# Loop over image pairs written out, row loads in 1 KB pieces with twelve buffers, and a reordered end of the image, in a two-layer convolution kernel

**Trace summary.** The page is one execution under the profiler, slowest core; times in us unless marked ns, Lnnn a source line. Parts: engine busy times, 40 slices in busy tenths (PEclk is TensorE's granted clock), DMA queues, the critical chain, the costliest instruction groups (busy, mean ns, idle before and its releaser), DMA issues.

```text
span 2883.9 us, 70514 instructions
## 1 busy us (share of the span) xinstructions
PE 2508.3 (87%) x25832; PEld 1981.3 (69%) x25832; DVE 1879.4 (65%) x3299; ACT 1212.8 (42%) x2129; POOL 739.9 (26%) x1018
## 2 busy tenths in 40 slices
PE   1699897998979899798979989799897998989987
PEld 0368594875848678495876848668495785848776
DVE  2277585766757577475766757577585775757755
ACT  0245262453625345263443525436263452535344
POOL 3514113141311414104151221413204141221410
PEclk9799899999999999899998998899999998999988
DMA  9412605344251532605345161442705335161402
GB/s 267 99 39 71 165 28 137 74 120 116 60 147 43 136 89 75 162 18 146 74 113 124 49 159 39 120 108 65 170 16 140 85 95 141 46 159 44 107 1 60
DMA packets 284766, 281.54 MB, mean 98 GB/s; under 512 B 14948, under 2 KB 277732, under 8 KB 277988
## 3 DMA queue, kind: packets, MB, share of 16 engines
q1 hardware_dynamic: 277248, 201.38, 27.5%
q0 software_dynamic: 5408, 73.67, 10.2%
q10 hardware_dynamic: 1732, 1.54, 0.2%
HBM read 209.42 MB, written 67.11 MB: 96 GB/s over the span
## 4 chain that ended last, share of the span: by engine, by line
PE 73%; DVE 10%; issue 6%; DMA 5%; ACT 3%; POOL 2%; ACTq 1%; DVEq 0%; SPq 0%; POOLq 0%
PE pw L1022 15%; PE pw L1039 13%; PE ps L1009 8%; PE ps L946 8%; PE ps L1064 7%; PE ps L1091 4%; PE ps L952 4%; DMA u<-in_x_dram 3%; DVE s_x L613 2%; PE pw L871 2%; PE pw L931 2%; PE ps L962 2%; PE pw L914 2%; DVE xr L635 2%; PE pw L905 1%
## 5 line engine op out<-in xcount | busy, mean ns | idle before, releaser
L1022 PE MATMUL pw<-fwd,xp 100*128 100x100 f32 x4096 | 569.5, 286 | 12.2 <-DVE s_x L613 7.1
L1022 PEld LDWEIGHTS pw<-fwd,xp 100*128 100x128 f32 x4096 | 533.8, 203 | 25.3 <-ACT xp L768 11.8
L398 POOL TENSOR_TENSOR pairs<-s_x 128x504 f32<-128x504 f32 (+1 forms) x272 | 276.2, 1016 | 1054.9 <-DMA s_x<-in_x_dram 843.7
L613 DVE COPY s_x<-pw 64x400 f32<-64x400 f32 x768 | 440.0, 573 | 150.3 <-PE pw L1022 141.9
L768 ACT COPY xp<-ps 100x512 f32<-100x512 f32 x512 | 297.8, 585 | 316.1 <-PE ps L1009 313.1
L1039 PE MATMUL pw<-wf,s_x 128*128 128x128 f32 x3200 | 400.2, 281 | 29.8 <-DVE s_x L613 29.8
L1039 PEld LDWEIGHTS pw<-wf,s_x 128*128 128x128 f32 x3200 | 376.0, 194 | 33.1 <-ACT s_x L781 28.3
L1009 PE MATMUL ps<-ident,s_x 128*100 128x128 f32 x2048 | 336.2, 293 | 25.1 <-DVE s_x L594 23.6
L796 ACT COPY u<-pw 128x512 f32<-128x512 f32 (+1 forms) x416 | 235.2, 569 | 285.9 <-PE pw L1039 285.9
L561 DVE TENSOR_TENSOR xr<-ps,xr 128x512 f32<-128x512 f32 x256 | 172.6, 683 | 273.1 <-PE ps L962 269.4
L625 DVE TENSOR_TENSOR u<-ps,u 100x512 f16<-100x512 f32 x512 | 313.2, 682 | 50.3 <-ACT u L807 47.4
(11 more groups left out here) (90 smaller groups left out, 2930.5 us busy)
## 6 DMA issues: line engine op xcount, KB each, us to landing
xr<-in_x_dram SPq DMA_DIRECT2D x32, 2048.0 KB, 19.5
out_dram<-xr POOLq DMA_DIRECT2D x64, 1024.0 KB, 12.4
s_x<-in_x_dram SPq DMA_DIRECT2D x496, 128.0 KB, 2.8
xp<-in_x_dram SPq DMA_DIRECT2D x192, 256.0 KB, 3.4
u<-in_x_dram SPq DMA_DIRECT2D x64, 256.0 KB, 3.9
wf<-in_p_w_dram POOLq DMA_DIRECT2D x1, 3200.0 KB, 14.0
xr<-in_q_w_dram POOLq DMA_DIRECT2D x1, 3200.0 KB, 21.4
s_x<-in_x_dram SPq DMA_DIRECT2D x16, 96.0 KB, 2.5
```

Source lines behind the costliest of these rows:

```text
L398: pool.tensor_tensor(two[:, :, 1:W - 1], dst[:, :, 0:W - 2], dst[:, :, 2:W], ALU.add).then_inc(pool_step, 1)
L613: ins = dve.tensor_copy(dst, src[:, v])
L1022: ins = pe.matmul(pw[(m // 2) % 2][:, m % 2, PX * j:PX * j + PX], px[m % 2][0:PX, P * j:P * j + P], fwd[0:PX, :], start=True, stop=True)
```

**Timings so far.**

| | before |
|---|---|
| time, median of 3 (lowest to highest) | 2897.05 us (2883.24 to 2898.36) |
| profiled execution, its own time | 2885.61 us |
| its span | 2883.9 us |
| mean granted TensorE clock | 0.933 of full |
| TensorE matmuls busy | 2508.3 us (87%), 25832 instructions |
| VectorE busy | 1879.4 us (65%) |
| ScalarE busy | 1212.8 us (42%) |
| GpSimd busy | 739.9 us (26%) |
| chain of waits, share of TensorE / VectorE / issue / DMA | 73% / 10% / 6% / 5% |
| DMA packets | 284766, of these 277732 of 512 B to 2 KB or less |
| instruction fetch queues | 3.72 MB and 1.24 MB |

**Reference program.**

```python
# x: (16, 64, 128, 128) f32
# layer 0
g = group_norm(x, groups=32)                 # 2 channels each, eps 1e-5
conv = conv2d(g, w[..., None] repeated to 3x3, pad 1) + conv_b
F = fftn(g, axes=(2, 3))[..., :16, :16]
K = fftn(w2d padded to 128x128)[..., :16, :16]
wave = ifftn(einsum('bcxy,kcxy->bkxy', F, K), s=(128, 128)).real
x = x + wave + conv + bias
# layer 1
g = group_norm(x, groups=32)
tiles = 10x10 windows of g at a step of 8    # 16 x 16 tiles per image
X = 2-D transform of each tile (10x10, complex)
Y = einsum('blixy,oixy->bloxy', X, weight_re + i weight_im)
x = x + real inverse transform of Y, inner 8x8 of each tile
```

**Change tried.**

- The loop on every engine becomes a Python loop: the instructions of all trips are written out.
- `rows_of_channels` loads two adjacent rows of a channel as one 1 KB piece: 64 row pairs times 2 channel groups over the partitions, where before a partition held one row of 512 B. There are twelve buffers, four in `xp` and eight in `u2`; a load into the latter waits for the last inverse of the image before.
- `rows_dft` runs by quarters, with 16 matmuls on 64 partitions of 256 columns each where there were 4 on 128 partitions of 512 columns, and one short matmul ahead of them. It uses the two banks of `pw[0]`.
- The scaled weights `w0s` and `w1s` become one tile `ws` with three blocks.
- `low_part` of the next image stands in front of the results of the last group; the last inverses use four banks; the first four `coefficients` are transposed after the fourth of these inverses; ScalarE evicts all eight coefficient banks.
- TensorE no longer waits for the last results at the end of an image but ahead of the taps.
- Ten matmuls whose result nobody reads (`keep_busy(10)`) stand in front of the tiles of the second layer.

```diff
-            if LAST > 0:
-                with eng.Fori(0, LAST) as it:
-                    for u in range(U):
-                        image(it, u, True)
+            for it in range(LAST):
+                for u in range(U):
+                    image(it, u, True)
...
 rows_of_channels (SyncE)
-                    sp.dma_start(xh[n % 4][:, :, :], x_v[it, u, 4 * n:4 * n + 4, :, :].rearrange("c h w -> h c w")
-                                 ).then_inc(xh_in[n % 4], 16)
+                    if n == 0 and not first:
+                        sp.wait_ge(z_full, upto(it, u, 1))
+                    if n == 4 and not first:
+                        sp.wait_ge(xh_read, upto(it, u, XH_CHUNKS))
+                        if it:
+                            sp.wait_ge(in_full, upto(it, u - 1, IN_ALL))
+                    if n >= XH_BUFS:
+                        sp.wait_ge(xh_read, upto(it, u, XH_CHUNKS, n - XH_BUFS + 1))
+                    sp.dma_start(xh[n % XH_BUFS][:, :, :, :].rearrange("p c v w -> p c (v w)"),
+                                 x_v[it, u, 4 * n:4 * n + 4, :, :].rearrange("(c g) (p v) w -> (g p) c (v w)", g=2, v=2)
+                                 ).then_inc(xh_in[n % XH_BUFS], 16)
...
 bands (GpSimd)
+                if more:
+                    pool.wait_ge(xh_read, upto(it, u + 1, XH_CHUNKS, XH_BUFS))
...
 image (VectorE)
                 transposed(it, u, 1)
+                if more:
+                    for q in range(4):
+                        low_part(it, u + 1, q)
                 for n in range(IN_FILLS):
                     result(it, u, 1, n)
-                    if more and 1 <= n < 5:
-                        low_part(it, u + 1, n - 1)
-                if more:
-                    for n in range(0, 8, 2):
-                        coefficients(it, u + 1, n)
...
 coefficients (ScalarE)
-                for n in range(1, 8, 2):
+                for n in range(8):
                     act.wait_ge(ft_full, upto(it, u, 8, n + 1))
...
 rows_dft (TensorE)
-                pe.matmul(wide[q % 2][32 * gq:32 * gq + 32, :], dft[:, :], xh[n % 4][:, :, :].rearrange("p c w -> p (c w)"),
-                          start=True, stop=True).then_inc(xh_read, 1)
+                if q:
+                    pe.wait_ge(a_done, upto(it, u, 4, q))
+                pe.matmul(pw[0][0:2 * TRUNC, 0, 0:1], dft[:, :], dft[:, 0:1], start=True, stop=True)
+                for par in range(2):
+                    for gq in range(4):
+                        for g in range(2):
+                            ins = pe.matmul(pw[0][32 * gq:32 * gq + 32, g, 0:2 * W],
+                                            dft2[C * g:C * g + C, 2 * TRUNC * par:2 * TRUNC * par + 2 * TRUNC],
+                                            xh[(4 * q + gq) % XH_BUFS][C * g:C * g + C, :, par, :], start=(par == 0), stop=(par == 1))
+                        if par:
+                            ins.then_inc(xh_read, 1)
...
 convolve (TensorE)
-                coefficients(it, u, range(0, FT_FIRST))
+                coefficients(it, u, range(4, 6))
+                if it or u:
+                    pe.wait_ge(in_done, upto(it, u, IN_ALL) - 2)
...
                 taps_of(0)
-                coefficients(it, u, range(FT_FIRST, 8))
-
-                pe.wait_ge(ft_even, upto(it, u, 4, 3))
-                pe.wait_ge(ft_odd, upto(it, u, 4, 3))
+                coefficients(it, u, range(6, 8))
+                if it or u:
+                    pe.wait_ge(in_done, upto(it, u, IN_ALL))
                 taps_of(1)
-                pe.wait_ge(ft_even, upto(it, u, 4, 4))
-                pe.wait_ge(ft_odd, upto(it, u, 4, 4))
+                pe.wait_ge(ft_done, upto(it, u, 8, 8))
                 waves_of(0)
...
 inverse (TensorE)
-                k = grp * IN_FILLS + n
-                if k >= 2:
-                    pe.wait_ge(in_done, upto(it, u, IN_ALL, k - 1))
+                banks = (2, 4)[grp]
+                if n >= banks:
+                    pe.wait_ge(in_done, upto(it, u, IN_ALL, grp * IN_FILLS + n - banks + 1))
...
 image (TensorE)
+                keep_busy(10)
                 pe.wait_ge(weight_done, 4)
                 pixels_and_spectra(it, u, 0, more)
...
                 for n in range(IN_FILLS):
                     inverse(it, u, 1, n)
-                pe.wait_ge(in_done, upto(it, u, IN_ALL, IN_ALL))
-
+                    if more and n == 3:
+                        coefficients(it, u + 1, range(0, 4))
```

More of the change, by code:

```diff
@@ L117, in constants @@
     out["dft"] = np.stack([e.real, e.imag], -1).reshape(H, 2 * TRUNC).astype(f32)
+    out["dft2"] = np.concatenate(2 * [out["dft"].reshape(C, 4 * TRUNC)], 0)
     r = np.zeros((2, K0, TRUNC, 4, 2, 4, TRUNC, 2))
@@ L144, in constants, with conv_preact_kernel @@
     return out
-def conv_preact_kernel(nc, x, p_w, q_w, cw0, cw1, w_mix, conv_b, bias, c_ident, c_ident16, c_gmean, c_fwd,
-                       c_inv, c_dft, c_taps, c_rows, c_cols, out):
+def conv_preact_kernel(nc, x, p_w, q_w, cw, w_mix, conv_b, bias, c_ident, c_ident16, c_gmean, c_fwd,
+                       c_inv, c_dft, c_dft2, c_taps, c_rows, c_cols, out):
     f32, f16 = mybir.dt.float32, mybir.dt.float16
@@ L168, in conv_preact_kernel @@
         xp = sb("xp", [P, 5 * 4 * W])
-        xh = [xp[:, 4 * W * r:4 * W * r + 4 * W].rearrange("p (c w) -> p c w", w=W) for r in (0, 1, 4)]
+        xh = [xp[:, 4 * W * r:4 * W * r + 4 * W].rearrange("p (c v w) -> p c v w", v=2, w=W) for r in (0, 1, 2, 4)]
         px = [xp[:, 4 * W * r:4 * W * r + 4 * W] for r in (2, 3)]
@@ L192, in conv_preact_kernel @@
         ft = u3[:, 0:4096].bitcast(f16).rearrange("p (h o) -> p h o", o=C)
-        u_t = xh[2].rearrange("p q (kx n) -> p q kx n", n=8)
+        u_t = xp[:, 16 * W:20 * W].rearrange("p (q kx n) -> p q kx n", q=4, n=8)
         y_t = xp[:, 0:12 * W].rearrange("p (q n) -> p q n", q=4)
         z_t = px[1][:, 0:4 * C]
-        xh.append(u3[:, 4608:5120].rearrange("p (c w) -> p c w", w=W))
+        xh += [u2[:, 4 * W * r:4 * W * r + 4 * W].rearrange("p (c v w) -> p c v w", v=2, w=W) for r in range(8)]
         ident, ident16 = sb("ident", [P, P]), sb("ident16", [P, P], f16)
         gmean, fwd, inv = sb("gmean", [P, P]), sb("fwd", [P, PX]), sb("inv", [P, 2 * KEPT], f16)
+        dft2 = sb("dft2", [P, 4 * TRUNC])
         dft, taps, rows = sb("dft", [P, 2 * TRUNC]), sb("taps", [P, 2 * K0, P]), sb("rows", [P, 8, H])
         cols = sb("cols", [P, W], f16)
-        w0, w1, wm = sb("w0", [P, P]), sb("w1", [P, P]), sb("wm", [P, 2 * K0 * C])
-        w0s, w1s = sb("w0s", [P, P]), sb("w1s", [P, P])
+        w, ws, wm = sb("w", [P, 3 * C]), sb("ws", [P, 3 * C]), sb("wm", [P, 2 * K0 * C])
         brow, b1 = sb("brow", [1, C]), sb("b1", [1, 1])
@@ L218, in conv_preact_kernel @@
         x_in = [sem(f"x_in{u}") for u in range(U)]
-        xh_in = [sem(f"xh_in{r}") for r in range(4)]
+        xh_in = [sem(f"xh_in{r}") for r in range(12)]
         x_out = [sem(f"x_out{u}") for u in range(U)]
@@ L238, in conv_preact_kernel @@
         ft_full = sem("ft_full")
-        ft_even, ft_odd = sem("ft_even"), sem("ft_odd")
+        ft_done = sem("ft_done")
         conv_full, conv_done = sem("conv_full"), sem("conv_done")
@@ L255, in conv_preact_kernel @@
         XH_CHUNKS = C // 4
+        XH_BUFS = 12
         BANDS = [M_TILE + 1, 3 * M_TILE + 1, 5 * M_TILE + 1, HALF]
-        FT_BANKS = [wide[0], wide[1], wide[2], wide[3], ps[2], ps[3], wide[0], wide[1]]
-        FT_FIRST = 6
         DVE_ROWS = 5
@@ L299, in rows_of_channels @@
                 for n in range(XH_CHUNKS):
[L301 to L309, removed]
-                        sp.wait_ge(z_full, upto(it, u, 1))
-                    sp.dma_start(xh[n % 4][:, :, :], x_v[it, u, 4 * n:4 * n + 4, :, :].rearrange("c h w -> h c w")
-                                 ).then_inc(xh_in[n % 4], 16)
+                    if n == 0 and not first:
+                        sp.wait_ge(z_full, upto(it, u, 1))
+                    if n == 4 and not first:
[7 more added lines that the diff above has]
+                                 ).then_inc(xh_in[n % XH_BUFS], 16)
             def halves(it, u):
@@ L344, in _ @@
             row_pairs(0, 1, False)
[L345 to L352, removed]
+            for it in range(1, TRIPS):
+                for u in range(U):
+                    rows_of_channels(it, u, False)
+                    sp.wait_ge(x_out[u], it * 64)
+                    halves(it, u)
+                    row_pairs(it, u, False)
         DVE_BOXES = 9
@@ L526, in constant_term @@
                 link(scale(it, u, 0))
-                dve.tensor_scalar(w0s[:, :], w0[:, :], sm[0][:, 6:7], None, ALU.mult)
-                dve.tensor_scalar(w1s[:, :], w1[:, :], sm[0][:, 6:7], None, ALU.mult)
+                dve.tensor_scalar(ws[:, :], w[:, :], sm[0][:, 6:7], None, ALU.mult)
                 dve.tensor_scalar(dcs[0:C, :], sm[0][0:C, 8:9], 2.0 * H * W, None, ALU.mult).then_inc(norm_ready, 1)
@@ L548, in low_part @@
```

(63 more changed lines are left out.)

**Estimate beforehand.** TensorE, busy 87% of the span, was taken as the bound. Loop -66, tail -65, loads -60, row transform +13 and fillers -15 gave about -193 us, 2704 us; with a little kept back for late loads, 2718 us, range 2660 to 2785.

**Outcome.** Change in run time: -3.5%.

The changed kernel takes 2790.92 us (median of 4 runs, 2788.60 to 2796.05) where the kernel before takes 2893.42 us beside it: a ratio of 0.9649, with a 95% interval of 0.9602 to 0.9697. That is faster by 102 us; 179 us were forecast (2718 us, range 2660 to 2785), and the time lies above the range.

A forecast was written before the change was run, and what follows sets the result against it.

The forecast's parts named there:

- Twelve buffers: Row loads: TensorE's waits of about 5 us in eight images, and the half clock after them, go: -60 us.
- late loads that stall every image by 5 us: Row loads: with slow row matmuls they give back all, ending at about 2920 us; chance of slower 0.02.
- The loop written out: Trip boundaries: six TensorE gaps of 11.90 us shrink to the ordinary step, about -66 us.
- The tail: First last inverse to first wave matmuls: fewer waits and less half clock save 4.3 us, times 15: -65 us.
- The row transform's 34 short instructions: Row transform: they replace 8 instructions of 1 us and add 0.2 us a quarter: +13 us.
- The feared case: Row transform: 32 small matmuls and weight loads don't overlap, 4 us a quarter; with late loads about 2920 us; slower 0.02.
- Fillers: Before the second layer's tiles: ten matmuls of about 1.3 us fill TensorE's wait and may hold the clock: -15 us.

**Why the prediction was wrong, and where it was right.**

The direction held and the time did not: 2718 us with 2660 to 2785 were forecast, 2790.92 us were measured.

**The main cause of the missing gain.** Behind an image's last inverse transforms, GpSimd's 4 MB of stores and SyncE's loads for the next row transform (16 chunks in four quarters) meet on the DMA engines, and the stores in large transfers go first: in 5 us they moved 1.43 MB and the loads 0.11 MB. TensorE can go on with the row transform only when they are nearly through. With the stores held back until the second quarter had been read, and nothing else altered, the changed kernel took 2645.68 us instead of 2790.92 us, and its waits for these loads fell from 87.4 to 1.3 us. With the stores started when they were, but cut into transfers of two rows, it took 2655.16 us. The time saved ahead of that point was largely turned into waiting at it.

**Twelve buffers were to remove the wait for loads (-60 us): the step that failed.** The waits for these loads rose from 40.0 to 87.4 us, 6.1 us on average in each of the last fourteen row transforms. Eight of the twelve buffers may be filled only behind the last inverse, just when the stores go out, and I took the wait for a matter of buffers without asking what else was on the DMA engines then. The prediction did name late loads that stall every image by 5 us, but only together with slow row matmuls and at a total of about 2920 us; in its sum it kept back 14 us for them. Put back alone in the changed kernel, the old loads and the old row transform gave 2841.64 us, so the new ones are worth 51 us there, near the forecast -60 and +13 us. That is a hit of the number only: the wait was not removed but had grown to 156.9 us by then, and the new loads, whose first quarter is loaded early, brought it down to 87.4 us.

**The loop written out (-66 us): the gap was found, its worth was not.** The 67.8 us of idle time at six trip boundaries went completely. Alone, the written-out loop gave 28 us (2896.28 to 2868.35 us), because in the images behind a boundary the idle time had covered the stores; without it the waits for loads went from 8 images and 40.0 us to 14 images and 86.1 us. The trace before had shown this: eight waits in the last fourteen row transforms, none of them in the six behind a gap. The terms were added as if they were independent.

**The tail (-65 us): right in the tail, not in the sum.** The tail is the stretch from the first of an image's last inverse transforms to the next image's first wave matmul. With the loop alone written out the tail took 20.16 us an image, with the whole change 15.36 us, 4.8 us less where 4.3 us were forecast, and TensorE was busy in all of it. ScalarE's eight evictions of about 1 us each were done at 1297.66 us, before the waves began at 1298.83 us, so they cost nothing, as forecast. But the stage behind it grew: with the new tail and the old row loads the wait for these loads was 11.2 us an image instead of 6.2 us, and it ended 28.6 us behind the first of these inverses instead of 28.7 us. All that this version (tail, fillers, loop) gained over the loop alone was 27 us (2868.35 to 2841.64 us), where the tail and the fillers were to bring 80 us: the time saved ahead of the stores' end was waited off behind it.

**The row transform's 34 short instructions (+13 us): right.** A quarter whose data were there took 0.99 us before (1206.70 to 1207.69 us) and 1.18 us after (1299.85 to 1301.03 us), 0.19 us more. The feared case, weight loads that don't overlap and 4 us a quarter, did not come.

**Fillers (-15 us): no gain.** Without the ten filler matmuls the kernel took 2782.44 us, 8 us less; a second build with them, whose only difference was a wait that held nothing, took 2788.21 us, and its runs overlap with those without fillers, so a small cost is likely and a gain of 15 us is ruled out. The fillers took 4.21 us where 1.3 us were forecast, for two reasons: ten matmuls are 20 instructions, of which eight take 1.06 us at full clock, and they ran at a granted clock of 0.54. They only moved the slow time from the tiles to themselves.

**What to carry to other kernels.**

Before adding up the idle times that a change removes, ask for each whether it hides a transfer: two waits that take turns from image to image have one cause behind them and are to be counted once. Where loads wait beside stores, look at packets and bytes of each queue in that stretch; a store in long rows can hold back a load in short ones for as long as it lasts. Moving the stores behind the loads that TensorE needs first, or cutting them small, can then be worth more than further buffers: here they brought 145 and 136 us.

**What the runs showed of the hardware.**

- Two busy queues moved 111 and 108 packets in 5 us, but 1.43 and 0.11 MB. In the first 4.6 us after SyncE had begun to issue the loads, none of their packets moved beside some 1 MB of stores.
- SyncE's issues are slow beside large stores: eight loads took 19.36 us to issue beside them, 5.45 us beside the same stores in small transfers and 4.64 us without stores.
- At a trip boundary TensorE stood for 11.90 us after its last matmul. The Trainium skill, Advanced Engine Details and Errata, section "Control Flow Timing", has about 51 ns for a branch; no run here shows a branch by itself, but by that figure it is a small part of the gap. The stores filled the DMA engines in that time too (104.0% for the store queue from 1505 to 1510 us); whether instructions had to wait behind them was not tried.
